# Transposing fp32 weights whole and subtracting their high halves on TensorE, with all centring of chunks 1 to 3 on GpSimd

### Which function is being tuned?

```python
# x (2, 1024, 2048), ctx (2, 2048, 2048)
def fake_quant(x, s, z):
    return (jnp.clip(jnp.round(x / s + z), 0, 255) - z) * s
x = x + tanh(g_xattn) * (fake_quant(layernorm(x)) @ fake_quant(ctx))
n = layernorm(x)
idx = 4-bit codes from bit planes 0 to 3 of qweight      # planes of 32 codes per int32
w_l = take_along_axis(lut4, idx, axis=1)                 # (2048, 2048), dense fp32
# the 8-bit branch is taken for rows whose norm is over 64
x = x + tanh(g_ffn) * (einsum('bsi,oi->bso', n, w_l) + bias)
```

### Which lines change?

`w_low` on POOL and the fp16 transposes go. PE transposes the selected fp32 tile as it is, ACT copies the result to fp16 as the high part, PE adds the high part times minus one to the same PSUM bank (`w_subtract`), and ACT copies the remainder as the low part. The pieces (1,0), (1,1) and (3,2) are centred on POOL and not on DVE. Orders are moved accordingly.

```diff
-CENTRES_AFTER = {(2, 1): ((1, 2), (1, 3)), (2, 2): ((2, 0), (2, 1)), (2, 4): ((2, 2),), (2, 5): ((2, 3),),
-                 (3, 2): ((3, 0), (3, 1)), (3, 4): ((3, 3),)}
+CENTRES_AFTER = {(1, 6): ((1, 0),), (2, 0): ((1, 1),), (2, 1): ((1, 2), (1, 3)), (2, 2): ((2, 0), (2, 1)), (2, 4): ((2, 2),), (2, 5): ((2, 3),),
+                 (3, 2): ((3, 0), (3, 1)), (3, 4): ((3, 2), (3, 3))}
-FILL_AFTER = {0: 4, 2: 5, 5: 6, 8: 7, 10: 8, 13: 9, 16: 10, 19: 11, 22: 12, 25: 13, 27: 14, 28: 15}
+FILL_AFTER = {0: 4, 2: 5, 5: 6, 8: 7, 10: 8, 13: 9, 16: 10, 19: 11, 22: 12, 24: 13, 26: 14, 28: 15}
+SUBTRACT_AFTER = {half + 1: m for half, m in FILL_AFTER.items() if m != UNITS - 1}
...
         # POOL: w_low and its calls go
             for n in range(2, UNITS):
-                w_low(n - 2)
...
         # ACT
                     if i == 0 and n >= 2:
-                        act.wait_ge(w_lo, n - 1)
+                        act.wait_ge(w_full, 2 * (n - 2) + 2)
...
+            def w_high(n, v=slice(0, 8)):
+                act.wait_ge(w_full, 2 * n + v.stop // 4)
+                A.activation(w_blocks(n, v, 0), w_banks(v), ACT.Copy).then_inc(w_hi, (v.stop - v.start) // 4)
+            def w_low(n, v=slice(0, 8)):
+                act.wait_ge(w_rest, 2 * n + v.stop // 4)
+                A.activation(w_blocks(n, v, 1), w_banks(v), ACT.Copy).then_inc(w_out, (v.stop - v.start) // 4)
             def unit_step(n):
+                if n <= EARLY:
+                    w_low(n - 1)
                 w_high(n)
-                if n <= EARLY:
-                    w_copy(n - 1)
...
-            w_high(0)
             for j in range(PIECES):
                 ctx_scale(1, j)
             leaves(2)
             ctx_scale(2, 0)
             ctx_scale(2, 1)
-            w_copy(0)
+            w_high(0)
             ctx_scale(2, 2)
             ctx_scale(2, 3)
+            w_low(0)
             x1_square(0)
             w_high(1)
             leaves(3)
             for j in range(PIECES):
                 ctx_scale(3, j)
             x1_square(1)
-            w_copy(1)
+            w_low(1)
+            x1_square(2)
             w_high(2)
-            x1_square(2)
             leaves(4)
...
         # DVE: ctx_centre(1, 0), (1, 1), (3, 2) and the last half's low part go
...
         # PE
+                        last = T.matmul(tp[:, v, k * P:(k + 1) * P], first_leaf(n)[:, (4 * v + k) * P:(4 * v + k + 1) * P],
+                                        ident32[:, :], start=k == 0, stop=True, is_transpose=True, skip_group_check=True)
+            def w_subtract(n, halves=range(2)):
+                for v in halves:
+                    pe.wait_ge(w_hi, 2 * n + (v + 1 if n == LAST else 2))
+                    T.matmul(tp[:, v].rearrange("p (k m) -> p k m", m=P), negative[:, :], w_blocks(n, slice(4 * v, 4 * v + 4), 0),
+                             start=False, stop=True, skip_group_check=True).then_inc(w_rest, 1)
...
             x1_chunk(1, fills={0: 0})
-            x1_chunk(2, fills={2: 1})
-            x1_chunk(CH - 1, PAIRS[0])
-            x1_chunk(CH - 1, PAIRS[1], {2: 2})
+            w_subtract(0)
+            x1_chunk(2, fills={0: 1})
+            w_subtract(1)
+            x1_chunk(CH - 1, PAIRS[0], {1: 2})
+            x1_chunk(CH - 1, PAIRS[1], subtracts={3: 2})
```

More of the change, by code:

```diff
@@ L47 @@
 LAST = UNITS - 1
-HALVED = (LAST - 1, LAST)
 BATCHES = OT // 2
@@ L142, in build @@
         leaf0 = sb("leaf0", [P, 1, UI], F32)
-        w_hl = sb("w_hl", [P, 2, 2, UI], F16)
         qw = sb("qw", [P, 2, 2, 4, WORDS], I32)
@@ L154, in build @@
         ident32 = sb("ident32", [P, P], F32)
+        negative = sb("negative", [P, P], F16)
         ones = sb("ones", [P, NC], F16)
@@ L178, in build @@
         tp = pb("tp", [P, 2, NC], F32)
-        tph = tp[:, :, :].bitcast(F16)
         mk = pb("mk", [P, 1024], I32)
@@ L200, in build @@
         q1_full, q1_out = sem("q1_full"), sem("q1_out")
-        w_full, w_out = sem("w_full"), sem("w_out")
+        w_full, w_hi, w_rest, w_out = sem("w_full"), sem("w_hi"), sem("w_rest"), sem("w_out")
         n_full, n_hi, n_lo = sem("n_full"), sem("n_hi"), sem("n_lo")
@@ L211, in build, with w_blocks, w_banks @@
         act_leaf_made, pool_leaf_made, selected = sem("act_leaf_made"), sem("pool_leaf_made"), sem("selected")
-        w_hi, w_lo, w_lo_last = sem("w_hi"), sem("w_lo"), sem("w_lo_last")
         f_done, y_scaled, y_ready, y_last = sem("f_done"), sem("y_scaled"), sem("y_ready"), sem("y_last")
         out_done = [sem("out_done0"), sem("out_done1")]
-        def parts(n):
-            return (slice(0, UI // 2), slice(UI // 2, UI)) if n in HALVED else (slice(0, UI),)
         def select_parts(n):
-            return parts(n) if n == LAST else (slice(0, UI),)
-        def split(n, v):
-            return n + v + 1 + sum(m < n for m in HALVED)
+            return (slice(0, UI // 2), slice(UI // 2, UI)) if n == LAST else (slice(0, UI),)
+        def w_blocks(n, v, e):
+            k = 8 * (n % 2)
+            return wT(n // 2)[:, k + v.start:k + v.stop, e]
+        def w_banks(v):
+            return tp[:, :, :].rearrange("p v (k m) -> p (v k) m", m=P)[:, v]
         def first_leaf(n):
@@ L299, in _ @@
             pool.memset(ident32[:, :], 0.0).then_inc(ident_zero, 1)
-            pool.wait_ge(ident_zero, 2)
-            for eye in (ident, ident32):
-                pool.affine_select(out=eye[:, :], in_=eye[:, :], compare_op=ALU.not_equal, fill=1.0, base=0,
+            pool.memset(negative[:, :], 0.0).then_inc(ident_zero, 1)
+            pool.wait_ge(ident_zero, 3)
+            for eye, one in ((ident, 1.0), (ident32, 1.0), (negative, -1.0)):
+                pool.affine_select(out=eye[:, :], in_=eye[:, :], compare_op=ALU.not_equal, fill=one, base=0,
                                    pattern=[[-1, P]], channel_multiplier=1).then_inc(ident_ready, 1)
[L304 to L308, removed]
             def leaf_made(n, i):
@@ L380, in _ @@
                         n_rows(m)
-            w_low(LAST - 1, 0)
-            w_low(LAST - 1, 1)
             out_add(Y_AFTER[LAST - 2])
-            w_low(LAST, 0)
         @block.scalar
@@ L440, in x1_square @@
                                  accum_out=sums[:, 1, t, c:c + 1]).then_inc(x1_squared, 1)
[L442 to L456, removed]
+            def w_high(n, v=slice(0, 8)):
[4 more added lines that the diff above has]
+                A.activation(w_blocks(n, v, 1), w_banks(v), ACT.Copy).then_inc(w_out, (v.stop - v.start) // 4)
             def unit_step(n):
+                if n <= EARLY:
+                    w_low(n - 1)
                 w_high(n)
-                if n <= EARLY:
-                    w_copy(n - 1)
                 if n == LAST - 2:
-                    w_copy(n)
+                    w_low(n)
                 leaves(n + 2)
@@ L543, in _ @@
             n_rows(1)
-            w_copy(2)
-            w_high(3)
+            w_low(2)
             x1_square(CH - 1, PAIRS[1])
@@ L554, in _ @@
                 n_high(n)
+                if n == 4:
+                    w_high(3)
                 if n + 2 < HALVES and n + 2 not in POOL_ROWS:
@@ L559, in _ @@
                 unit_step(n)
[L560 to L563, removed]
+            w_high(LAST - 1)
+            w_low(LAST - 1)
+            for v in (slice(0, 4), slice(4, 8)):
                 w_high(LAST, v)
-                w_copy(LAST, (v,))
+                w_low(LAST, v)
         @block.vector
@@ L792, in _ @@
             some(3)
-            ctx_centre(1, 0)
             for t in range(NT):
                 x1_add(0, t)
-            ctx_centre(1, 1)
             some(2)
@@ L803, in _ @@
             some(8)
-            ctx_centre(3, 2)
             some(1)
@@ L817, in _ @@
                 pass
-            dve.wait_ge(w_hi, split(LAST, 1))
-            part = parts(LAST)[1]
-            V.tensor_tensor(w_hl[:, LAST % 2, 1, part], first_leaf(LAST)[:, part], w_hl[:, LAST % 2, 0, part], ALU.subtract).then_inc(w_lo_last, 1)
             for o in range(len(Y_AFTER), OT):
@@ L844, in w_fill @@
                 for v in halves:
[L845 to L848, removed]
+                    pe.wait_ge(selected, SELECTS * (n + 1 + (v if n == LAST else 0)))
                     if n:
@@ L892, in off_middle, with x1_chunk @@
                             T.matmul(acc[:, t], c1k[:, e], c2m[:, e2], start=False, stop=False)
-            def x1_chunk(c, tiles=range(NT), fills={}):
+            def x1_chunk(c, tiles=range(NT), fills={}, subtracts={}):
                 for j in range(PIECES):
@@ L914, in x1_chunk @@
                         w_fill(fills[j])
+                    if j in subtracts:
+                        w_subtract(subtracts[j])
             def ffn(n):
@@ L930, in ffn @@
                         last = T.matmul(dst, w[:, 1], nT[:, k, 0], start=False, stop=k == KT - 1)
+                        if n == LAST - 1 and v == 1 and k == 8 * h + 5:
+                            w_subtract(LAST, (0,))
```

(8 more changed lines are left out.)

### Where does the old version spend its time?

The page is one execution under the profiler, slowest core; times in us unless marked ns, Lnnn a source line. Parts: engine busy times, 40 slices in busy tenths (PEclk is TensorE's granted clock), DMA queues, the critical chain, the costliest instruction groups (busy, mean ns, idle before and its releaser), DMA issues.

```text
span 253.2 us, 3080 instructions; the slowest of 8 cores (247.1 to 253.2 us)
## 1 busy us (share of the span) xinstructions
PE 188.0 (74%) x1056; PEld 99.0 (39%) x1056; DVE 219.5 (87%) x329; ACT 171.4 (68%) x189; POOL 182.0 (72%) x145
## 2 busy tenths in 40 slices
PE   0005079869939969977569895994998986998794
PEld 0004044324414434446455543443553542444351
DVE  3789899817926999998999999999999999999971
ACT  2306889875985986279997659588584694928630
POOL 2579669745992999509936777999959999799600
PEclk9999757968997999997799999998999999799999
DMA  4999976999994010000000001010100100001101
GB/s 89 300 324 332 316 223 144 298 316 330 329 274 149 0 47 3 4 3 0 0 3 0 0 3 41 0 45 1 41 3 0 41 14 28 3 0 41 41 11 74
DMA packets 13510, 24.50 MB, mean 97 GB/s; under 512 B 2736, under 2 KB 3760, under 8 KB 12976
## 3 DMA queue, kind: packets, MB, share of 16 engines
q1 hardware_dynamic: 13488, 24.19, 30.9%
HBM read 22.09 MB, written 2.10 MB: 96 GB/s over the span
## 4 chain that ended last, share of the span: by engine, by line
DVE 39%; PE 33%; issue 14%; ACT 7%; DMA 4%; SPq 1%; POOL 1%; DVEq 0%; ACTq 0%
DVE leaf L669 23%; PE acc L910 22%; DMA xs<-x 4%; DVE area L766 4%; PE acc L928 3%; DVE mk L648 3%; PE acc L929 3%; PE acc L930 3%; DVE st L699 3%; PE tp L855 2%; DVE area L726 2%; DVE b L635 1%; ACT unread L439 1%; ACT w_hl L456 1%; ACT area L447 1%
## 5 line engine op out<-in xcount | busy, mean ns | idle before, releaser
L669 DVE COPY_PREDICATED leaf<-mk,leaf 128x1024 f32<-128x1024 uint8 (+1 forms) x119 | 142.7, 1241 | 2.1 <-ACT leaf L405 0.2
L315 POOL TENSOR_SCALAR leaf<-b,lutd,lut 128x1024 f32<-128x1024 uint8 x91 | 109.4, 1213 | 29.5 <-DVE leaf L669 20.6
L910 PE MATMUL acc<-area,q_area 128*128 128x512 f16 x256 | 63.1, 411 | 10.3 <-issue 9.2
L405 ACT ACTIVATE leaf<-b,lut,lutd 128x1024 f32<-128x1024 uint8 x37 | 43.6, 1234 | 7.9 <-DVE b L635 4.9
L308 POOL TENSOR_TENSOR w_hl<-leaf,w_hl 128x1024 f16<-128x1024 f32 (+1 forms) x17 | 33.4, 1964 | 17.1 <-ACT w_hl L456 17.0
L910 PEld LDWEIGHTS acc<-area,q_area 128*128 128x128 f16 x256 | 26.3, 105 | 45.6 <-issue 19.5
L430 ACT ACTIVATE area<-area,par,der 128x2048 uint8<-128x2048 f32 (+1 forms) x16 | 32.7, 2084 | 8.1 <-PE acc L910 5.4
L456 ACT ACTIVATE w_hl<-leaf 128x1024 f16<-128x1024 f32 (+1 forms) x18 | 17.1, 958 | 23.0 <-DVE leaf L669 23.0
L855 PE MATMUL tp<-ident,w_hl 128*128 128x128 f16 x256 | 18.9, 230 | 13.0 <-POOL w_hl L308 13.0
L840 PE MATMUL acc<-ident,area 128*128 128x128 f16 x64 | 7.2, 302 | 28.5 <-DVE area L726 28.5
L928 PE MATMUL acc<-area 128*128 128x512 f16 x64 | 25.0, 391 | 3.1 <-ACT area L447 3.0
(11 more groups left out here) (88 smaller groups left out, 216.6 us busy)
## 6 DMA issues: line engine op xcount, KB each, us to landing
area<-ctx SPq DMA_DIRECT2D x16, 1024.0 KB, 10.3
xs<-x SPq DMA_DIRECT2D x4, 1024.0 KB, 12.3
out<-q_area SPq DMA_DIRECT2D x8, 256.0 KB, 2.0
qw<-planes SPq DMA_DIRECT2D x4, 256.0 KB, 3.3
lut<-lut SPq DMA_DIRECT2D x1, 64.0 KB, 4.3
par<-par SPq DMA_DIRECT2D x1, 3.0 KB, 3.0
bia<-bias SPq DMA_DIRECT2D x1, 4.0 KB, 14.6
```

The source lines that it names most:

```text
L315: G.tensor_scalar(leaf[:, i], b0_bytes(n), lutd[:, n // 2, i:i + 1], lut[:, n // 2, 2 * i:2 * i + 1], ALU.mult, ALU.add).then_inc(pool_lea ...
L405: A.activation(first_leaf(n) if i == 0 else leaf[:, i], b0_bytes(n), ACT.Identity, bias=lut[:, n // 2, 2 * i:2 * i + 1], scale=lutd[:, n / ...
L669: V.copy_predicated(L[dst][:, part], mk_bytes[:, bit - 1, part], L[src][:, part]).then_inc(selected, 1)
L910: last = T.matmul(acc[:, t], q1T[:, t, k], q2[:, c % 2, k], start=k == 0, stop=k == KT - 1)
```

### How long did it take before?

| what | value |
|---|---|
| time, median of 3 runs | 253.05 us (252.63 to 253.29) |
| the profiled execution's own time | 254.97 us |
| its span on the slowest core | 253.2 us |
| PE busy | 188.0 us (74%) |
| DVE busy | 219.5 us (87%) |
| ACT busy | 171.4 us (68%) |
| POOL busy | 182.0 us (72%) |
| DVE, predicated copies (L669) | 142.7 us, 119 of them |
| POOL, low parts (L308) | 33.4 us, 17 of them |
| ACT, high parts (L456) | 17.1 us, 18 of them |
| PE, transposes of the weights (L855) | 18.9 us, 256 of them |

### What was predicted before the run?

DVE was taken to bound the kernel from chunk 3 on. 253.05 us plus 4 for DVE's wait, less 0.7 for ACT's relief, plus 0.5 in the tail gave about 256.8; predicted 256.3 us, between 252 and 259.

### What happened to the run time?

The edit cost 1.4% of the run time.

The change took 257.07 us (median of 5 executions) against 253.14 us before: a ratio of 1.0138, 95% interval 1.0089 to 1.0187. Timed once more, beside other executions of the kernel before, it came to 1.0112 (1.0028 to 1.0196). It is slower, by about 1%. Each ratio here is to executions of the kernel before that were timed beside the run; their median was 255.15 us (25 of them) beside the first four experiments and 255.36 us (16) beside the three after those, so a time alone is not to be held against 253.14 us.

A forecast was written before the change was run, and what follows sets the result against it.

The forecast's parts named there:

- PE has spare time, so PE work costs little as long as nobody waits for it: From chunk 3 on, where DVE bounds: a unit costs PE only the two subtracting matmuls more.
- VectorE stands about 4.5 us for the last leaf of unit 3: Chunk 3: DVE wants that leaf at 97.50 us, but it is ready near 102; counted as 4 us.
- the order of ScalarE that was forecast: Chunks 1 to 3: unit 0's low copy waits for PE's subtraction, with squares, unit 1's high copy and two leaves behind.
- the 8.5 that were counted: ACT: PE's subtraction of unit 0 issued after chunk 1, at about 80 us; chunk 3's scaling begins near 88.5.
- The three centres leave VectorE where it waits for PE anyway: Three ctx pieces centred on POOL instead of DVE; the sum has no term for them.
- A tail of 0.5 more, a relief of ScalarE of 0.7: PE's order in the tail's last half costs about 0.5 us; ACT is relieved of about 0.7 in the layernorm stage.
- Transposes and selects: In the units: eight fp32 transposes take 1.05 us, about like sixteen fp16; losing POOL's 2.14 us subtraction should not speed selects.

The follow-up runs named there:

- the first four experiments: On the change: leaves of units 2 and 3 before centres (1.006); unit 14's subtraction after 6 matmuls; both (0.9974); three centres back on DVE (1.004).
- the three after those: The change with leaves before centres and unit 2 transposed later (1.0071); the change unaltered (1.0112); the change with unit 0's transposes issued twice (258.84 us).

### Why was the prediction right, and for partly wrong reasons?

The forecast was 256.3 us (252 to 259), slower; 257.07 was measured. The direction and the size held, but the sum came out through terms that were not the measured ones. In the mean core the stages add up to 1.4 us more and not to the 3.2 of the forecast, so that the slowest core came this near the forecast is in part luck.

**Main cause.** The change put work on TensorE's row at the two places where the rest of the kernel waits for it, and at the first of them made GpSimd's leaves late as well. Between VectorE's last add of chunk 1 and its second add of chunk 3 the stage went from 24.0 to 27.1 us. VectorE waits 6.6 us there for the last leaves of units 2 and 3, which GpSimd makes behind its centres, and the stage ends right behind VectorE's selects. PE's row is nearly as long. It now subtracts twice there (0.43 us from the first to the next matmul). It transposes unit 2's weights in the first half of chunk 3 (its first pair of token tiles) and not in the second (0.9 us), after waiting up to 1.6 us for ScalarE's low copy of unit 1. And it stands 0.6 to 1.1 us where chunk 3's program jumps over a block that these inputs never need; against that, its stand at the same jump of chunk 2 fell from 2.0 to 2.8 us to at most 0.7. With GpSimd's leaves ahead of its centres the stage took 26.8 us; with unit 2's transposes moved back into the second half as well, 23.8 us on five of eight cores (28.2 on the others, where PE stood 3.3 to 3.5 us at the jump). At the end, from the last select on, the kernel takes 10.9 us in place of 9.4, since PE runs twelve matmuls (2.6 us) between the transposes of unit 14 and their subtraction; with the subtraction after six of them that end took 9.5 us. With that and the leaves ahead of the centres, but unit 2's transposes where the change has them, the kernel took 253.74 us, ratio 0.9974 (0.9928 to 1.002), where the change has 1.0138.

**"PE has spare time, so PE work costs little as long as nobody waits for it."** This step failed. It was read from the units, where PE does wait for selects. In chunks 2 and 3 PE's row alone holds the stage at 26.8 us once the leaves come earlier, and in the last two units PE is the one waited for. A share of 74% over the span hid that.

**"VectorE stands about 4.5 us for the last leaf of unit 3."** The wait was there, 3.25 us, behind the order of ScalarE that was forecast: its scaling of chunk 3 began 8.2 us after PE's end of chunk 1 (82.75 against 74.5), near the 8.5 that were counted. A second wait of 3.38 us for unit 2's last leaf was not foreseen. The mechanism was right: VectorE's selects behind that wait do end the stage. But the wait is not the price: with GpSimd making those leaves first, it fell from 6.6 to 1.8 us and the stage only from 27.1 to 26.8. Two rows ran side by side, and PE's, only 0.3 us the shorter, was not summed.

**"The three centres leave VectorE where it waits for PE anyway."** Nearly right. Put back on VectorE, with the rest of the change kept, the stage took 26.2 us and the kernel 255.08 us, ratio 1.004 (1.0006 to 1.0074): the move of the centres cost some 0.9 us of the stage, which is 27.1 with it, and brought nothing.

**"A tail of 0.5 more, a relief of ScalarE of 0.7."** The tail was mis-sized: 1.5 us. The relief did not come: from the second to the last add of chunk 3 it is 10.1 us against 9.9 before.

**Transposes and selects.** Right: eight fp32 transposes take 1.04 us, sixteen fp16 ones took 1.06, and the selects were no faster without GpSimd's subtraction beside them (from the last add of chunk 3 to the last select 129.8 us against 129.4).

**What was missed.** Chunk 1 became 3.85 us shorter (18.81 to 14.96). PE used to stand 2.4 to 3.9 us ahead of the last piece of that chunk, at the jump over the unused block. With the change it stands at most 1.0 there. That is 2.9 us of the 3.85 in the mean of the cores, and most of the rest is a lower clock that followed the stand on four of them. The reason is a side effect: ScalarE's leaf of unit 2 now waits 8.35 us for PE's transposes of unit 0, so the scaling of chunk 2 and the loads of chunk 3 start later, and the transfers pause just ahead of the jump (94 GB/s from 64 to 69 us on one core, 330 before). With those transposes one chunk earlier the transfers went through (337 GB/s), PE stood 2.2 to 3.3 us again on all cores, chunk 1 took 18.4 us in place of 15.0, and the kernel took 262.01 us beside 253.53 for the kernel before, in one execution of each. So the change costs far more than it shows; a delay in it gives 3.85 us back by accident.

**What stays open.** The stages sum to 1.4 us more, and the mean core span of the timed executions rose by 1.1 us in the first comparison (against 250.5 in 21 later executions of the kernel before) and 1.7 in the second; the time, that of the slowest core, rose by 1.4 and 1.1%, some 3.5 and 2.8 us. The slowest core was 3.4 and 2.7 us over the mean with the change and 2.3 and 2.6 before. Why the cores spread more was not settled; the two comparisons rest on 3 and 4 executions of the change.

### What carries over to other kernels?

Sum the rows of all engines between two points of the chain before work is moved to an engine that looks idle: a mean busy share says nothing about the stage where the others wait for it. When a wait is found, take it away and look at the stage, not at the wait: here 4.8 us of waiting for GpSimd went and 0.3 us was won, because TensorE's row was nearly as long. Where a step is split in two with another engine between them, put the halves as far apart as that engine needs and no further; twelve matmuls in place of six cost 1.3 us at the end of this kernel.

### What did the runs show of the hardware that was not expected?

PE's stand at the jump over the unused block is not a fixed price. Before the change it was 2.7 to 3.6 us in chunk 0, 2.4 to 3.9 in chunk 1 and 2.0 to 2.8 in chunk 2, while ctx was loading in the first two. With the loads pausing ahead of it, it was at most 1.0 in chunk 1. Doubling eight transposes ahead of the jump, so that PE's program had as many instructions there as before, did not bring it back (at most 1.6); letting the loads run on did (2.2 to 3.3).

The stand follows one packet. In chunk 1 a 16 KB packet of the instruction queue started between 0.2 us before and 1.5 us after PE reached the jump before the change, between 0.3 before and 0.7 after with the loads running on, but 1.9 to 3.1 us before it with the loads pausing; where PE stood, it went on 2.4 to 3.8 us after the start. Loads are not all of it. At the jump of chunk 2 before the change no ctx was loading any more, but sixteen short transposes stood directly in front of it: the packet started only 0.4 to 0.6 us ahead, and PE stood 2.0 to 2.8 us. With 40 matmuls in front (chunk 3 before the change) it started 3.0 to 3.1 us ahead and PE did not stand; with 32 (chunk 2 with the change), 1.8 to 3.1 us ahead and at most 0.7. That the short instructions in front are the reason was not tested by a run of its own. The page "Runtime: NRT & Kernel Launch" of the Trainium skill, section "Instruction fetch mechanics", says that a taken branch whose target lies outside the window of fetched blocks forces a fetch by DMA before execution goes on; the trace agrees in that PE waits for nothing else there and goes on only after the packet, and gives the size, which the page does not. It also shows jumps at which PE does not stand, since the packet had started 3 us ahead.

The stand moves, too: when PE came to chunk 3's first pair earlier, it stood 3.3 to 3.5 us at that jump on three cores, where the packet started 0.9 us after PE reached it, and 0.4 on the others, where it started over 5 us ahead; the three lost there what the edit had won. Why the packet came late on them is open.

After such a stand the matmuls can run slower for a while, but not always. In the run with unit 0's transposes earlier, PE stood 2.63 us from 69.2 us on core 4, the granted clock from 72 to 76 us was 0.62 of full speed, between its two levels of 1.2 and 2.4 GHz, and the 16 matmuls that followed took 5.22 us, 0.33 each. On core 3 of the same execution PE stood 2.64 us, the clock stayed at 1.00, and the 16 took 3.63 us. In the kernel before, it fell after chunk 1's stand on four of the eight cores, and chunk 1 took 19.6 us on these and 18.0 on the others.
